# Sixteen gather indices copied at once, and a reordered exit of the second attention layer, in a graph network kernel

## What was changed

IDX goes from 4 to 16: one instruction copies the indices of a whole block, two gathers before the block begins, instead of four instructions of four indices, each two gathers ahead of its use. In the exit, TensorE first makes the degrees alone (50 products of one column into a bank of their own), then the 25 pairs as before, with the two products of the scale put in before pair 12. ScalarE evacuates all 25 pairs (before, VectorE took the 13 even ones), and does the two square roots before pair 5 and the low part of the first half before pair 20. VectorE begins with the layer norm of the first half, then degrees and scale, then the split.

```diff
@@ -72,7 +72,7 @@
 HEAD = 16
 STEPS = 8
 BQ = 32
-IDX = 4
+IDX = 16
 AHEAD_IDX = 2
 PER_BLOCK = STEPS * NGR // NBLK
 BIG = 1.0e30
@@ -593,6 +593,10 @@
         def pair(n):
             return ((bank[0], bank[1]), (bank[2], bank[3]), (bank[5], bank[7]))[n % 3]
+        STD_AFTER = 5
+        TOP_AFTER = 12
+        LOW_AFTER = 20
+
         def pn_sum(b):
             return bank[b % 4][0:NT, 0:2 * QC].rearrange("p (t q) -> p t q", q=QC)
@@ -606,6 +610,7 @@
         agg_sum = bank[6][0:AGG, 0:WG * WH]
         seg_sum = bank[6][0:EF, WG * WH:WG * WH + GN]
+        degrees = bank[4][0:NT, 0:T]
         gat_den = bank[4][0:NT, 0:2 * H]
         gat_sum = bank[4][0:NT, 0:2 * H * F]
         gat_tr = bank[4][0:2 * F, 0:NT]
@@ -1361,12 +1366,6 @@
                         logit_parts(d, b)
                         d.drain().then_inc(s("redo_made"), 1)
-        def per_node_vector(d):
-
-            for b in range(0, B, 2):
-                d.wait_ge(s("pn_psum"), b + 1)
-                v.tensor_copy(per_node[:, 2 * b:2 * b + 2, :], pn_sum(b)).then_inc(s("pn_evac"), 1)
-
         ln_count = [0]
         def layer_norm(d, t):
@@ -1418,10 +1417,8 @@
         def degrees_vector(d):
-            d.drain()
-            d.wait_ge(s("agg_stored"), 16 * B * 2)
-            d.wait_ge(s("pn_evac_act"), B // 2)
-            v.tensor_scalar(colm[:, 3, :], per_node[:, :, 0], 1.0, None, ALU.add)
+            d.wait_ge(s("deg_psum"), 1)
+            v.tensor_scalar(colm[:, 3, :], degrees, 1.0, None, ALU.add)
             d.drain()
             v.tensor_scalar(colm[:, 0, :], colm[:, 3, :], 0.0, None, ALU.is_gt)
             v.tensor_scalar(colm[:, 1, :], colm[:, 3, :], 1e-30, None, ALU.max)
@@ -1664,12 +1661,13 @@
             win_overflow_vector(d, 1)
             redo_vector(d, 1)
             per_node_weights_vector(d)
-            per_node_vector(d)
-            degrees_vector(d)
-            top_scale(d, 0)
+            d.wait_ge(s("agg_stored"), 16 * B * 2)
             for h in halves(0):
                 t = half(h)
                 layer_norm(d, t)
+                if h == halves(0)[0]:
+                    degrees_vector(d)
+                    top_scale(d, 0)
                 v.tensor_tensor(xin[:, t, :], x_sb[:, t, :], bc(dinv[:, t], 2, F), ALU.mult)
                 d.drain()
                 parts_half(d, 0, xin, t)
@@ -1891,12 +1889,18 @@
         def per_node_tensor(pe):
             pe.wait_ge(s("we_made"), 1)
+            for t in range(T):
+                last = mm(degrees[:, t:t + 1], lhsT=seg_t[:, t * NT:(t + 1) * NT], rhs=we[:, 0:1], start=True, stop=True)
+            last.then_inc(s("deg_psum"), 1)
             for b in range(B):
+                if b == TOP_AFTER:
+                    top_scale_tensor(pe, 0)
                 if b >= 4:
-                    pe.wait_ge(s("pn_evac_act" if b % 2 else "pn_evac"), (b - 4) // 2 + 1)
+                    pe.wait_ge(s("pn_evac"), b - 3)
                 for half in range(2):
                     last = mm(pn_sum(b)[:, half, :], lhsT=seg_t[:, (2 * b + half) * NT:(2 * b + half + 1) * NT], rhs=we, start=True, stop=True)
                 last.then_inc(s("pn_psum"), 1)
+            pe.wait_ge(s("pn_evac"), B)
         def by_group(out):
             return out.rearrange("p (g n) -> p g n", n=GN)
@@ -2026,7 +2030,8 @@
                 redo_tensor(pe, layer)
             per_node_tensor(pe)
             for n in range(6):
-                top_scale_tensor(pe, n)
+                if n:
+                    top_scale_tensor(pe, n)
                 if n >= 3:
                     extra_tensor(pe, n)
                 conv_tensor(pe, n)
@@ -2189,9 +2194,14 @@
         def per_node_scalar(act):
             act.wait_ge(s("agg_stored"), 16 * B * 2)
-            for b in range(1, B, 2):
+            for b in range(B):
+                if b == STD_AFTER:
+                    std_scalar(act, half(halves(0)[0]))
+                    std_scalar(act, slice(0, T))
+                if b == LOW_AFTER:
+                    low_features(act, 0, 0)
                 act.wait_ge(s("pn_psum"), b + 1)
-                act_(per_node[:, 2 * b:2 * b + 2, :], pn_sum(b), ACT.Copy).then_inc(s("pn_evac_act"), 1)
+                act_(per_node[:, 2 * b:2 * b + 2, :], pn_sum(b), ACT.Copy).then_inc(s("pn_evac"), 1)
         def std_block(act, b, n):
@@ -2205,6 +2215,12 @@
                 if not (first(i) and u == 0):
                     std_block(act, i * UNIT + u - 1, n)
             std_block(act, B - 1, n)
+
+        def low_features(act, n, at_):
+
+            act.wait_ge(s("x_hl"), 2 * n + at_ + 1)
+            t = half(halves(n)[at_])
+            act_(x_two[:, t, :], x_one[:, t, :], ACT.Copy, scale=1.0 / LOW).then_inc(s("x_low"), 1)
         def conv_scalar(act, n):
             def sums(par, k):
@@ -2212,12 +2228,11 @@
                 act.wait_ge(s("cv_y"), k)
                 act_(aggs, bank[par][:, 0:BN], ACT.Copy, scale=scl[:, n, 1:2]).then_inc(s("cv_aggc"), 1)
-            for at_, h in enumerate(halves(n)):
-                act.wait_ge(s("x_hl"), 2 * n + at_ + 1)
-                t = slice(h * TH, (h + 1) * TH)
-                act_(x_two[:, t, :], x_one[:, t, :], ACT.Copy, scale=1.0 / LOW).then_inc(s("x_low"), 1)
+            for at_ in range(2):
                 if n == 0 and at_ == 0:
                     std_scalar(act, half(halves(0)[1]))
+                else:
+                    low_features(act, n, at_)
             def transposed(k):
                 act.wait_ge(s("cv_yT"), k + 1)
@@ -2252,8 +2267,6 @@
                 win_overflow_scalar(act, layer)
                 redo_scalar(act, layer)
             per_node_scalar(act)
-            std_scalar(act, slice(0, T))
-            std_scalar(act, half(halves(0)[0]))
             for n in range(6):
                 if n < 3:
                     conv_scalar(act, n)
```

More of the change, by code:

```diff
@@ L316, in build @@
             "redo_cleared redo_x redo_loaded redo_den redo_rec redo_psum redo_y redo_tanh redo_h redo_hT redo_hTc redo_v redo_made redo_stored "
-            "conv_w we_made pn_psum pn_evac pn_evac_act out_stored ln_var ln_std passed_sp passed_pool "
+            "conv_w we_made deg_psum pn_psum pn_evac out_stored ln_var ln_std passed_sp passed_pool "
             "ov_cleared ov_zeroed ex_loaded ex_again ex_psum ex_done cnt_evacuated low_free top_x top_xt top_xb x_hl x_low cv_self cv_psum cv_aggc cv_y cv_ev cv_yT cv_yTc cv_f cv_done bn_sum bn_mean bn_var bn_std "
```

## The computation

```python
x = _layernorm(x + _L0_gnn_ref(...))      # two graph attention layers, 4 heads
x = _layernorm(x + _L1_gnn_ref(...))      # three GCN convolutions, edge weights
x = _layernorm(x + _L2_gnn_ref(...))      # segment_sum(x[src], dst)
x = _layernorm(x + _L3_gnn_ref(...))      # two convolutions with edge features, batch norm

def _gat_conv(x, src, dst, W, al, ar, b, act):
    z = (x @ W).reshape(N, H, F)
    el = jnp.sum(z * al, axis=-1)
    er = jnp.sum(z * ar, axis=-1)
    e = jax.nn.leaky_relu(el[src] + er[dst], 0.2)
    m = jax.ops.segment_max(e, dst, num_segments=N)
    ex = jnp.exp(e - m[dst])
    s = jax.ops.segment_sum(ex, dst, num_segments=N)
    out = jax.ops.segment_sum(z[src] * (ex / s[dst])[..., None], dst, num_segments=N) + b
    return act(out)

def gcn_conv(x, W, b, src, dst, ew):      # self loops of weight 1 appended
    deg = jax.ops.segment_sum(ew2, dst2, num_segments=n)
    dinv = jnp.where(deg > 0, jax.lax.rsqrt(deg), 0.0)
    norm = dinv[src2] * ew2 * dinv[dst2]
    return jax.ops.segment_sum((x @ W)[src2] * norm[:, None], dst2, num_segments=n) + b
```

## Where the time went without the edit

| | |
|---|---|
| median of 3 runs | 7778.76 us (7776.7 to 7785.98) |
| profiled execution: its own time, span | 7801.06 us, 7799.1 us |
| busy PE, PEld, DVE, ACT, POOL | 60%, 40%, 48%, 28%, 44% |
| gathers (L844) | x3136, 3144.8 us busy on POOL, mean 1003 ns |
| index copies (L826), four indices each | x784, 193.8 us busy on POOL, mean 247 ns |
| last gather starts | 5820.6 us |
| granted TensorE clock, 40 slices | 0.5 to 0.6 up to slice 31, then 0.9 |
| DMA, GB/s in the slices | 94 to 139 in the attention layers, 218 in slice 31, 292 to 414 behind it |

### One profiled run, no edit

How to read it: one execution, slowest core, us unless ns; L and a number is a source line. 1 busy time by engine, 2 the same in 40 slices (tenths; PEclk the granted TensorE clock), 3 DMA queues, 4 the chain that set the end, 5 groups by cost and what they waited for, 6 DMA issues and landing times.

```text
span 7799.1 us, 121634 instructions
## 1 busy us (share of the span) xinstructions
PE 4672.0 (60%) x31749; PEld 3116.4 (40%) x31749; DVE 3729.8 (48%) x10803; ACT 2182.3 (28%) x6178; POOL 3468.2 (44%) x4137
## 2 busy tenths in 40 slices
PE   1556556656656655345455445554547888888875
PEld 1233333333333333223233223232325777676765
DVE  4455566546555554445554554455454111223444
ACT  0334444434444443223233233233332000000000
POOL 4656666556656553665666565666550000000000
PEclk9666666666666666566666666565667999999998
DMA  5444444444444443434344344444445989899987
GB/s 94 109 127 121 139 133 137 116 125 131 121 128 140 114 134 102 103 103 115 105 122 114 103 109 115 107 114 108 117 119 218 414 341 414 345 414 399 369 329 292
DMA packets 847601, 1376.36 MB, mean 176 GB/s; under 512 B 413399, under 2 KB 596584, under 8 KB 831277
## 3 DMA queue, kind: packets, MB, share of 16 engines
q1 hardware_dynamic: 562451, 863.04, 31.7%
q0 software_dynamic: 128976, 222.12, 12.5%
q10 hardware_dynamic: 156040, 289.55, 10.6%
HBM read 1000.91 MB, written 373.27 MB: 176 GB/s over the span
## 4 chain that ended last, share of the span: by engine, by line
PE 24%; issue 22%; DVE 15%; DMA 12%; another core or an unknown queue 12%; ACT 6%; DVEq 4%; SPq 3%; ACTq 2%
DMA arena<-adj_w_d 7%; PE bank L1744 6%; DMA arena<-adj_c_d 4%; PE bank L1765 4%; ACT arena L2043 3%; PE bank L1746 3%; PE bank L1907 3%; PE bank L1908 2%; PE bank L1911 2%; DVE arena L1076 2%; DVE arena L1228 1%; PE bank L1738 1%; DVE arena L1159 1%; DVE arena L1103 1%
## 5 line engine op out<-in xcount | busy, mean ns | idle before, releaser
L844 POOL DMA_INDIRECT arena<-table_d,arena x3136 | 3144.8, 1003 | 1910.1 <-issue 955.7
L1744 PE MATMUL bank<-arena 128*128 128x500 f16 x3750 | 1333.9, 491 | 795.8 <-issue 554.2
L1765 PE MATMUL bank<-arena 128*65 128x40 f32 x7500 | 872.3, 271 | 1062.8 <-issue 1010.9
L1765 PEld LDWEIGHTS bank<-arena 128*65 128x65 f32 x7500 | 770.9, 189 | 1156.5 <-issue 1128.5
L2043 ACT ACTIVATE arena<-arena 128x128 f16<-128x128 f16 x3750 | 1120.7, 394 | 108.6 <-issue 65.8
L1744 PEld LDWEIGHTS bank<-arena 128*128 128x128 f16 x3750 | 421.9, 119 | 1532.2 <-issue 1334.2
L1907 PE MATMUL bank<-arena 125*128 125x250 f16 x3750 | 868.9, 276 | 170.2 <-DMA arena<-adj_w_d 126.0
L1908 PE MATMUL bank<-arena 125*128 125x250 f16 x3750 | 865.0, 275 | 0.0
L1746 PE MATMUL bank<-arena 128*128 128x500 f16 x1875 | 670.0, 462 | 148.3 <-issue 143.1
L1076 DVE TENSOR_SCALAR arena<-arena 128x500 f16<-128x500 f16 x1875 | 584.8, 366 | 279.2 <-remote 166.4
L1738 PE MATMUL bank<-arena 128*34 128x10 f32 x3750 | 229.6, 193 | 675.0 <-issue 453.0
(11 more groups left out here) (263 smaller groups left out, 4504.1 us busy)
## 6 DMA issues: line engine op xcount, KB each, us to landing
arena<-adj_w_d SPq DMA_DIRECT2D x720, 625.0 KB, 10.7
arena<-adj_c_d SPq DMA_DIRECT2D x345, 625.0 KB, 11.7
adj_w_d<-arena ACTq DMA_DIRECT2D x125, 1250.0 KB
arena<-msg_d SPq DMA_DIRECT2D x1250, 103.5 KB
msg_d<-arena POOLq DMA_DIRECT2D x196, 552.0 KB
adj_c_d<-arena ACTq DMA_DIRECT2D x125, 625.0 KB
arena<-table_d,arena POOLq DMA_INDIRECT x3136
arena<-in_edge_features ACTq DMA_DIRECT2D x625, 51.0 KB
```

The lines of the kernel that those rows point to most:

```text
L844: g_.indirect_dma_start(ring[:, i, k * XC:(k + 1) * XC], None, table_d[layer], bass.IndirectOffsetOnAxis(ap=idx_cur[:, i, k:k + 1], axis=0 ...
L1744: mm(wb, lhsT=row_oh[:, slot, c, i, :], rhs=col_oh[:, slot, c, :], start=(c == 0 and i == 0), stop=(c == CH - 1 and i == 1))
L1765: last = mm(out, lhsT=rows_sl[:, g, w, c, 0:AGG], rhs=grh[:, g, w * CH + c, :], start=(c == 0), stop=(c == CH - 1))
```

## On the chip

The kernel now needs 1.6% more time.

The changed kernel takes 7890.25 us, median of 10 runs (7857.72 to 7919.29), against 7768.57 us (7714.07 to 7790.91) for the kernel before on the same chip: ratio 1.0161, 95% interval [1.0134, 1.0188]. It is slower by about 122 us; the profiled execution has a span of 7880.0 us (7799.1 before).

What follows compares the result with a forecast made beforehand. The prediction took VectorE's steps to pace the attention layers' gathers, not GpSimd, and the second layer's exit to be a serial chain. Sum: 7778.8 - 10.5 (exit) - 7 (index copies) = 7761 us, range 7740 to 7777.

Steps and rivals of the forecast that it cites:

- Step 1: Attention layers: VectorE's steps pace the gathers, GpSimd waiting 769.1 + 348.1 us, so removing index copies mostly lengthens those waits.
- Step 2: Attention layers: dropping 588 of 784 index copies gains 7 us, from each layer's first block and copy-VectorE conflicts.
- Step 3: Exit of the second layer: degrees first starts the second feature copy 11.6 us earlier, 10.5 us after handovers.
- Step 4: Convolutions behind the exit: transfers run at full share, 1.02 at 414 GB/s, so the whole 10.5 us shift reaches the end.
- The way named for the slower side: Attention layers: closer gathers crowd loads and VectorE, losing 25 us while the exit gains ten: 7794 us.

## Looking back

### Why the prediction was wrong

**The cause of the loss.** The main cause is that three of four index copies a block of sixteen gathers are gone from GpSimd's instructions. Changing only the copies to sixteen indices made the kernel 1.12% slower (interval 0.90 to 1.34); changing only the exit left it at 0.9983 of the time before (0.9964 to 1.0002). Putting three useless copies a block back into the changed kernel cut its loss from 1.61% to 0.52%, and seven useless copies, one before every second gather, made it 3.6% faster than the kernel before (7478.80 us, ratio 0.9645, interval 0.9579 to 0.9711). The time is lost in the attention layers, and most of what the profiles show of it is TensorE standing still with no releaser: over both layers its idle time of that kind was 2017 us before, 2162 us after and 1820 us with seven useless copies. A copy of 0.2 us is worth more to the kernel than it costs: it fills most of the 0.30 us that GpSimd would stand idle between two gathers, and delays the next gather by 0.06 us (1.30 us from start to start at the least instead of 1.24). Why it helps so much is not shown.

**Step 1: GpSimd is paced by VectorE, so it does not bound the layers. Right, and not enough.** It waits longer for VectorE after the change, 1210.1 us ahead of gathers at the main step instead of 769.1 us ahead of gathers and 348.1 us ahead of copies. The step that failed is the conclusion that a faster engine off the critical path can then only wait longer. What it does between two waits had changed: rows of gathers with almost no copy between them. The hint stood in the profile before: aggregation products with 464.2 us of idle time between 200 and 2800 us, of which 437.2 us was "issue", time with nothing to wait for. The prediction did not ask what else was running in that time.

**Step 2: taking away the index copies was priced as a gain of 7 us. Wrong in sign.** It was an estimate that no row fixed. The change lost about 87 us by itself (1.12% of 7780 us), most of it in the first attention layer: profiled, the layers took 2912.8 and 2774.3 us with the index change alone, against 2843.5 and 2762.8 us in the kernel before. The 145 us of copies that went were never 145 us of GpSimd's time: as each delays a gather by 0.06 us only, the 588 copies stand for an estimated 35 us.

**Step 3: the reordered exit of the second layer was priced as a gain of 10.5 us. Direction possible, size wrong.** The term mis-sized is the 50 degree products, put at 11.0 us by counting a product as one record: "x16" for 3.52 us. In this kernel an fp32 product stands in the profile as two records (50 calls of the pair loop are x100 in 21.86 us), so 50 degree products are x100 too and took 21.0 us before the pairs began (from 5991.94 to 6012.96 us). VectorE had the first half's variance at 6001.9 us and then stood idle for 17.74 us until ScalarE's first square root at 6019.34, which stands behind five evacuations (the first at 6014.26) and a table load of 1.28 us. The second feature copy came 1.1 us earlier than before (59.16 against 60.30 us from the first product of the exit) instead of 10.5. From the last exponential to the end it is 1908.4 us with the whole change and 1904.2 us with the exit alone, against 1906.4 us before. The measured ratio of the exit alone, 0.9983, is a gain of about 13 us that its interval does not separate from zero, and of which the traces place 2 us in the exit.

**Step 4: the convolutions run at full DMA share and pass a shift on. It could not be tested,** as there was hardly a shift; the share is 1.02 in both profiles.

**The way named for the slower side had the right place and sign, with too small a price.** It said that gathers which follow one another more closely crowd the loads and VectorE, and gave the layers a loss of 25 us; the index change alone cost about 87 us. A slower kernel was given a chance of 0.07. Its mechanism is not borne out as told: GpSimd's own time a gather fell only from 1.370 to 1.338 us, and the idle time that grew most is TensorE's.

**How the gathers hinder.** In the traces, aggregation products start 0.06 or 0.11 us apart when nothing disturbs them, and in a row of gathers (the changed kernel, 1060 to 1068 us) 1.43 or 2.10 us apart. Of successive TensorE steps in the layers of the kernel before, 0.6% were slow (over 0.6 us) with no gather near, 2.6% during the first four gathers of an unbroken row, 34% at the ninth to twelfth and 67% at the 21st to 24th. A long row also means that GpSimd lags, so this order alone proves no cause. The runs with added copies do show that GpSimd's instructions between the gathers change the time of the kernel, since the copies compute nothing that is used. They do not show that the spacing of the gathers is the way: seven copies in one place delay a gather by about 0.75 us a block and gained 1.7%, seven spread ones delay gathers by an estimated 0.4 us a block and gained 3.6%. Over all nine kernels the time falls as GpSimd's own time a gather (the length of the layers less its waits for others) rises, from 1.338 us (ratio 1.0161) to 1.415 us (0.9645), a relation that no run isolates. A shortage of DMA bandwidth is unlikely: in the layers the DMA engines are busy 0.38 to 0.46 of the time in every variant. The Trainium skill, "SBUF — State Buffer", section "SBUF: two separate sides", says that on the engine side only the port pair shared by GpSimd and VectorE causes contention, and that TensorE never waits on anyone. By that rule a port of SBUF is not what holds TensorE for 1.2 to 1.9 us at a time; no run here tests it. What does hold it stays open.

**What stays open.** Why a useless copy helps, and why spread copies help more than the same copies in one place (3.6% against 1.7%), while for three a block no difference is seen (1.0052 spread, 1.0028 in one place). Three further semaphore waits a block without copies gave 1.0092, which does not stand clear of the index change alone (1.0112). The two halves of the change multiply to 1.0095 where the whole gave 1.0161; the last 0.7% was not traced. More than seven copies a block were not tried, nor any pause made without copies.

### What to carry to other kernels

Before an engine off the critical path is made faster, ask what it does to the others while it works: if TensorE or VectorE shows much idle time with no releaser, line it up with that engine's instructions. Where a stream of indirect DMAs has slack, an added cheap instruction before every second gather is worth a try: seven of them a block of sixteen gathers gained 3.6% here, though by a way that is not known, so it has to be measured in each kernel. The price of an instruction is read from the starts of its neighbours and not from its busy time: a copy of 0.2 us moved the next gather by 0.06 us. And when a count is taken from a profile, check one known loop: here an fp32 product is two records.

### What the runs showed that had not been expected

- Seven useless GpSimd copies a block turn the slower changed kernel into one 3.6% faster than the kernel before: 7478.80 against 7754.77 us.
- The slow steps come in fixed sizes: between aggregation products of the changed kernel they cluster at 0.7, 1.4, 2.1 and 2.8 us, in the kernel before at the first three.
- The slower GpSimd's own pace, the faster the kernel: 1.338 us of its own time a gather in the slowest of the nine kernels, 1.415 us in the fastest.
